# Three steps of the H chunks placed anew, where the weight products of a decoder layer go over to its tile loop

## The chip, the cores and the metric

One Trainium2 chip; the kernel uses 1 of its cores. The metric is the device time of one execution in microseconds, as the median over runs. A core has TensorE (PE, with PEld for its weight loads), VectorE (DVE), ScalarE (ACT), GpSimd (POOL) and SyncE (SP), each with an instruction stream of its own; they wait for one another by semaphores. PE writes to PSUM, 8 banks of 128 partitions by 512 fp32 numbers.

## What is computed

A pre-norm decoder layer over 4 by 512 rows of 256 numbers (in the attention the axis of 4 is time, 512 the batch). Cut to what matters:

```python
def reference(x, ctx_1024, ...):
    x = x + _L0_attn_ref(_layernorm(x), ...)
    x = x + _L0_xattn_ref(_layernorm(x), ctx_1024, ctx_1024, ...)
    return x + _L0_ffn_ref(_layernorm(x), ...)

def _L0_xattn_ref(queries, keys, values, Wq, bq, Wk, bk, Wv, bv, Wo, bo):
    q = (queries @ Wq + bq).reshape(bs, nq, H, D_KEY).transpose(0, 2, 1, 3)
    k = (keys @ Wk + bk).reshape(bs, nk, H, D_KEY).transpose(0, 2, 1, 3)
    v = (values @ Wv + bv).reshape(bs, nk, H, D_VALUE).transpose(0, 2, 1, 3)
    att = jnp.einsum('bhqd,bhkd->bhqk', q, k) / np.sqrt(D_KEY)
    att = jax.nn.softmax(att, axis=-1)
    out = jnp.einsum('bhqk,bhkd->bhqd', att, v)
    return out.transpose(0, 2, 1, 3).reshape(bs, nq, H * D_VALUE) @ Wo + bo
```

The first attention is over 4 time steps with distances as logits; the feed-forward layer picks 256 rows for each of 8 experts. The change concerns the second one, the cross attention: 16 heads of 64, against 64 context rows for each of 4 batch entries.

## The kernel before

The rows are 16 tiles of 128. Part 1 does the first attention in 4 blocks (j = 0 to 3: T, q, M, y are its products) and, mixed into it, the weights of the cross attention. These are folded: G = Wq k^T, so that the scores of a tile are xn2 G (16 heads by 64 context rows are 1024 columns, two banks), and H = v Wo, so that the output is P H. Both are built in 8 chunks c of two heads each: `KV_product(c)` on PE and `KV_evac(c)` on ACT give k and v, `G_product(c)` and `H_product(c)` the products. fp32 numbers are split in a high part, rounded to fp32r by ACT (`G_hi`, `H_hi`), and the rest as a low part (`G_lo`, `H_lo`), and each later product is three products (`product3`, lines L1008 to L1010). The low part of G is made by DVE (`low_parts`, L612), that of H chunks 0 to 5 by DVE too (`dve_H`, L984); H chunks 6 and 7 are copied out by ACT as `H_raw` (L969) and subtracted by POOL (`pool_H`, L976).

Part 2 is a pipeline over the 16 tiles, steps k from -3 on: in a step PE transposes the normalised rows of tile k + 3 (`row_transposes`, L1018), makes the scores of tile k + 2 (two halves, banks 0 and 1 for even tiles, 2 and 3 for odd ones), transposes the probabilities of tile k (L1049) and multiplies them with H. DVE splits the transposed rows (`xT_low`, L1040), takes maxima (L1400) and subtracts them (L1409), sums (L1380) and splits the transposed probabilities (`PT_low`, L1367); ACT does the exponential (L1222) and the high parts; POOL scales by the sums. Part 3 and 4 are the choice of rows and the experts.

The order on each engine is written out by hand. H chunks 5, 6 and 7 come within the first steps of part 2 (`run_steps`): on PE chunks 5 and 6 ahead of step -3, chunk 7 ahead of step 0; on ACT chunk 5 ahead of step -3, chunks 6 and 7 ahead of an exponential; on DVE chunk 5 by a table of its own, `H_BEFORE_LOW`, as the first thing of part 2. Each engine takes its instructions in that order.

Which PSUM bank a product writes is set by tables (`G_BANKS`, `H_BANKS`), and from the list `turns` each product learns what must have been read out of its bank before: `bank_free` waits for the last reader of the product that had the bank ahead of it. Chunk 5 has banks 4 and 7, chunk 7 banks 5 and 7:

```python
        def H_turns(c):
            by, n = (H_ready, c) if c < BY_POOL else (H_raw_ready, c - BY_POOL)
            return [(f"H{c}{m}", H_BANKS[c][m], by, 2 * n + m + 1) for m in range(2)]
...
        H_BEFORE = ((5, 6), (), (), (7,))
        H_BEFORE_ACT, H_BEFORE_EXP = ((5,), (), (), ()), {-2: 6, -1: 7}
        H_BEFORE_LOW = ((5,), (), (), ())
```

So H7's second half, in bank 7, waits until `H_ready` counts 12, which is the low part of the second half of chunk 5; H7 waits for both of its banks before its first product.

Of the kernel before, what the change touches and what calls it, by code (L numbers as in the profile page):

```python
# [13 lines left out]
def build_program(nc, A, out):  # L14
# [108 lines left out]
    with ctx:  # L123
# [137 lines left out]


        G_BANKS = (5, 5, 5, 5, 5, 5, 5, 2)
        H_BANKS = ((2, 3), (2, 3), (2, 3), (2, 3), (2, 3), (4, 7), (2, 5), (5, 7))

        def KV_turns(c):
            return [(f"KV{c}", 4, V_ready, c + 1)]
# [177 lines left out]
        def act_part1(act):  # L445
# [61 lines left out]
            def G_evac(c):  # L507

                for h in range(2):
                    ps = bank_full(act, f"G{c}{h}")  # L510
                    a.activation(of_head(G_hi, c, h), by_chunk(ps), ACT.Copy, scale=DK ** -0.5).then_inc(G_hi_ready, 1)
# [61 lines left out]
            KV_evac(5)  # L573
            H_high(1)
            G_evac(4)
            H_high(2)
            KV_evac(6)
            mixT_evac(3)
            H_high(3)
            G_evac(5)  # L580
# [171 lines left out]
        def pe_part1(pe):  # L752
# [146 lines left out]
            KV_product(5)  # L899
            H_product(1)  # L900
            G_product(4)
            H_product(2)
            KV_product(6)
            mix_transpose(3)
            H_product(3)
            y_product(3)
# [15 lines left out]

        H_BEFORE = ((5, 6), (), (), (7,))
        H_BEFORE_ACT, H_BEFORE_EXP = ((5,), (), (), ()), {-2: 6, -1: 7}
        H_BEFORE_LOW = ((5,), (), (), ())

        def run_steps(step, H_chunk, H_before=H_BEFORE):

# [48 lines left out]
                                    ALU.subtract).then_inc(H_late_ready, 1)  # L977

        def dve_H(dve):
            def H_chunk(c):  # L980
                for m in range(2):
                    ps = bank_full(dve, f"H{c}{m}")
                    dve.wait_ge(H_hi_ready, 2 * c + m + 1)
                    nc.vector.tensor_tensor(H_lo[:, m::2, c], v3(ps[:], 2), raw(H_hi[:, m::2, c]),  # L984
                                            ALU.subtract).then_inc(H_ready, 1)
            return H_chunk
# [18 lines left out]
        def product3(out_ps, hi, lo, rhs_hi, rhs_lo, first, last_one):  # L1005

            t = nc.tensor
            t.matmul(out_ps, hi, rhs_hi, start=first, stop=False)  # L1008
            t.matmul(out_ps, hi, rhs_lo, start=False, stop=False)  # L1009
            return t.matmul(out_ps, lo, rhs_hi, start=False, stop=last_one)  # L1010

        def row_transposes(pe, n, ps):

# [67 lines left out]
        def pe_step(pe, k):  # L1081
            t = nc.tensor
            nxt, new, cur, old = k + LEAD_T, k + LEAD, k, k + (-LAG)
            if k is STEPS[1]:
                for by, count in last_of_part1:
                    pe.wait_ge(by, count)

            def transposes_of_first_tile(g):
                pe.wait_ge(*last[4 + g])
                if g == 0:  # L1090
                    pe.wait_ge(first_prob_ready, 1)
                else:
                    pe.wait_ge(prob_ready, 1)
                prob_transposes(0, g)

            if cur.within(NT) and cur.n > 0:
                n = cur.n
                pe.wait_ge(PT_ready, 2 * n)
                for g in range(2):
                    pe.wait_ge(prob_ready, n + 1)  # L1100
                    prob_transposes(n, g)
            if nxt.within(NT) and nxt.n > 0:
                mm = row_transposes(pe, nxt.n, banks[6])
            if old.within(NT):
                if not nxt.within(NT):
                    pe.wait_ge(xT_ready, NT)
                mm = x2_transposes(pe, old.n)
            if k is not STEPS[0]:
                mm.then_inc(T_full, 1)
            if new.within(NT):  # L1110
                s, n, b = new.slot, new.n, new.group
                pe.wait_ge(xT_ready, n + 1)
                wait(pe, shifted, n - 1)
                for g in range(2):
                    if n < 2:
                        pe.wait_ge(*last[2 * s + g])
                    cols = slice(g * 512, (g + 1) * 512)
                    for m in range(MC):
                        mm = product3(sc(s)[g][:], xT_hi[:, s, m], xT_lo[:, s, m], G_hi[:, m, b, cols],
                                      G_lo[:, m, b, cols], m == 0, m == MC - 1)  # L1120
                    if n == 0 and g == 0:
                        mm.then_inc(first_scores_full, 1)
                    if g == 1:
                        mm.then_inc(scores_full, 1)
                    if n == LEAD:
                        transposes_of_first_tile(g)
            if cur.within(NT):
                n = cur.n
                wait(pe, x2_ready, n)
                if n == 0:  # L1130
                    pe.wait_ge(*last[7])
                    pe.wait_ge(H_ready, 2 * BY_POOL)
                if n in (0, NJ):
                    pe.wait_ge(H_late_ready, NC - BY_POOL + n // NJ)
                for g in range(2):
                    pe.wait_ge(PT_ready, 2 * n + g + 1)
                    mm = out_product(banks[7], n, range(4 * g, 4 * g + 4))
            if old.within(NT):
                mm = logits_product(pe, old.n)
            if cur.within(NT):  # L1140
                mm.then_inc(out_full, 1)
# [55 lines left out]
        def act_step(act, k, H_chunk):  # L1197
            a = nc.scalar
            ahead, nxt, new, cur, old = k + LEAD_T + 1, k + LEAD_T, k + LEAD, k, k + (-LAG)
            if cur.within(NT):  # L1200
                PT_high(act, cur.n, (1,) if cur.n == 0 else (0, 1))
            if old.within(NT):
                x2T_evac(act, old.n)
            if nxt.within(NT) and nxt.n > 0 and nxt.n != 2:
                xT_high(act, nxt.n, banks[6])
            if ahead.within(NT) and ahead.n > 1 and ahead.n != 3:
                rows2(act, ahead.n)
            for nth in halves_at(k):
                W_high(act, nth)
            if old.within(NT):  # L1210
                xn3_row(act, old.n)
            if new.within(NT):
                s, n = new.slot, new.n
                if k in H_STEPS and k.n in H_BEFORE_EXP:
                    H_chunk(H_BEFORE_EXP[k.n])
                if n == 0:
                    xT_high(act, 2, banks[6])
                    rows2(act, 3)
                if n == 1:
                    PT_high(act, 0, (0,))  # L1220
                act.wait_ge(shifted, n + 1)
                a.activation(prob[:, s], prob[:, s], ACT.Exp).then_inc(exp_ready, 1)  # L1222
# [147 lines left out]
        def dve_step(dve, k, order, H_chunk):  # L1370
# [4 lines left out]
                add_out(dve, n, banks[7])  # L1375
            if nxt.n == 2:
                xT_low(dve, 2, banks[6])
            if normed.within(NT):
                dve.wait_ge(exp_ready, normed.n + 1)
                last = v.tensor_reduce(sums[:, normed.slot], prob[:, normed.slot], AX.X, ALU.add)  # L1380
# [8 lines left out]
            if cur.within(NT):  # L1389
                PT_low(dve, cur.n, (1,) if cur.n == 0 else (0, 1))  # L1390
            if nxt.within(NT) and nxt.n > 0 and nxt.n != 2:
                xT_low(dve, nxt.n, banks[6])
            if new.within(NT):
                s, n = new.slot, new.n
                wait(dve, PT_full, 2 * (n - 1))
                head_banks = lambda g: (slice(8 * g, 8 * g + 8), v3(sc(s)[g][:], 8))

                def maxima(g):
                    hs, ps = head_banks(g)
                    v.tensor_reduce(mx[:, s, hs], ps, AX.X, ALU.max).then_inc(max_ready, 1)  # L1400

                def shift(g):
                    hs, ps = head_banks(g)
                    dve.wait_ge(max_ready, 2 * n + g + 1)
                    pairs = lambda ap: ap.rearrange("p (a h) k -> p a h k", h=2)
                    shifted_to = pairs(prob[:, s, hs])
                    if new.group % 2:
                        shifted_to = shifted_to[:, :, ::-1]
                    return v.tensor_tensor(shifted_to, pairs(ps),  # L1409
                                           pairs(mx[:, s, hs].unsqueeze(2).to_broadcast([P, 8, CK])), ALU.subtract)  # L1410

                if n == 0:
                    dve.wait_ge(first_scores_full, 1)
                    maxima(0)
                    shift(0)
                    dve.wait_ge(scores_full, 1)
                    maxima(1)
                else:
                    dve.wait_ge(scores_full, n + 1)
                    maxima(0)  # L1420
                    maxima(1)
                    shift(0)
                ins = shift(1)
                ins.then_inc(shifted, 1)
                if n == 1:
                    PT_low(dve, 0, (0,))

        def dve_drain(dve, order):
# [720 lines left out]
```

## Time and profile before

| | |
|---|---|
| median of 3 runs | 345.98 us (345.63 to 346.8) |
| the profiled execution | 345.0 us, span of its trace 342.9 us |
| granted clock of TensorE, mean | 0.964 of 2.4 GHz |
| busy share of the span | PE 92%, PEld 82%, DVE 84%, ACT 55%, POOL 60% |
| part 1 ends, part 2 begins | at about 84 us |
| the tile loop | to about 205 us |

All views of the trace count microseconds from the start of the span. In the timeline a row is a run of like instructions: its start, the time from there to the end of the last, the engine, the line, the operation, out<-in, shapes and the count, and in brackets the idle time of the engine just before, with what ended it. Matmuls of one accumulation overlap, so their times add up to more than the stretch they take.

### The profile page before, as it was taken

How to read it: one execution, taken by the hardware profiler on the slowest of the kernel's cores; microseconds unless marked ns; L12 is line 12 of the kernel's file. 1: busy time of each engine (PE TensorE's matmuls, PEld its weight loads, DVE VectorE, ACT ScalarE, POOL GpSimd, SP SyncE). 2: the span in 40 equal slices, each digit the busy share in tenths (PEclk: the TensorE clock that was granted, in tenths of full speed). 3: DMA queues.
4: the chain of work that ended last, by engine and by line, in shares of the span. 5: the costliest groups of instructions: out<-in, count | busy, mean ns of one | idle time of the engine just before them, and what ended most of it. 6: DMA issues, size and time to landing. Idle time of an engine off the chain costs nothing.

```text
span 342.9 us, 6258 instructions
## 1 busy us (share of the span) xinstructions
PE 316.6 (92%) x2218; PEld 279.6 (82%) x2218; DVE 287.9 (84%) x662; ACT 189.7 (55%) x376; POOL 204.4 (60%) x262
## 2 busy tenths in 40 slices
PE   7998998898999999999999984369999999999995
PEld 7877786675788999999999983258999998999995
DVE  2899899988889988788888788778798899899973
ACT  2677566348756465666664564782417557552430
POOL 3688897860774558887888865606056516624344
PEclk9999999999999999999999996559999999999999
DMA  8970000000000407225141619301158758603222
GB/s 249 364 284 1 2 0 0 2 0 1 2 2 15 138 18 216 65 91 164 53 138 38 193 38 302 139 1 47 20 187 242 198 216 228 172 17 61 33 31 48
DMA packets 23998, 34.40 MB, mean 100 GB/s; under 512 B 1800, under 2 KB 20448, under 8 KB 23840
## 3 DMA queue, kind: packets, MB, share of 16 engines
q1 hardware_dynamic: 20112, 29.36, 25.5%
q0 software_dynamic: 3024, 4.33, 6.9%
q10 hardware_dynamic: 832, 0.32, 0.5%
q8 instruction: 18, 0.29, 0.4%
q14 instruction: 12, 0.10, 0.1%
HBM read 27.71 MB, written 6.29 MB: 99 GB/s over the span
## 4 chain that ended last, share of the span: by engine, by line
PE 68%; DVE 14%; POOL 8%; ACT 4%; issue 4%; POOLq 0%; ACTq 0%; DVEq 0%
PE bank L1008 8%; PE bank L1010 8%; PE bank L1009 8%; PE bank L1868 6%; PE q_banks L1008 4%; PE q_banks L1010 4%; PE q_banks L1009 4%; PE bank L1049 4%; PE bank L1869 3%; PE bank L787 2%; POOL acc L422 2%; PE q_banks L1705 2%; ACT signs L1661 2%; PE bank L825 1%; PE q_banks L954 1%
## 5 line engine op out<-in xcount | busy, mean ns | idle before, releaser
L1960 POOL DMA_INDIRECT out_x<-ybuf,idx x15 | 24.8, 1652 | 41.3 <-DVE ybuf L1986 39.2
L1868 PE MATMUL bank<-W,h_hi 128*128 128x512 f32 x112 | 40.8, 405 | 0.1
L1008 PE MATMUL bank<-H,PT_hi 128*128 128x256 f32 x128 | 36.7, 286 | 0.8 <-DVE PT_lo L1367 0.7
L1010 PE MATMUL bank<-H,PT_lo 128*128 128x256 f32 x128 | 36.2, 283 | 0.0
L1009 PE MATMUL bank<-H,PT_hi 128*128 128x256 f32 x128 | 36.2, 283 | 0.0
L1222 ACT ACTIVATE prob<-prob 128x1024 f32<-128x1024 f32 x16 | 16.9, 1058 | 33.1 <-DVE prob L1409 33.1
L1898 ACT ACTIVATE hbuf<-bank,b_cols 128x256 f32<-128x256 f32 x32 | 13.4, 471 | 36.9 <-PE bank L1010 36.9
L1869 PE MATMUL bank<-W,h_lo 128*128 128x256 f32 x112 | 31.4, 280 | 0.0
L1264 POOL TENSOR_TENSOR prob<-prob,rsum 128x1024 f32<-128x1024 f32 (+1 forms) x16 | 28.7, 1796 | 1.3 <-DVE rsum L1386 1.3
L1921 POOL DMA_INDIRECT xg<-xn_rows,idx x16 | 19.6, 1226 | 16.5 <-DVE idx L2019 12.5
L1008 PEld LDWEIGHTS bank<-H,PT_hi 128*128 128x128 f32 x128 | 24.5, 191 | 1.9 <-DVE PT_lo L1367 0.9
L1868 PEld LDWEIGHTS bank<-W,h_hi 128*128 128x128 f32 x112 | 21.1, 189 | 5.1 <-DVE h_lo L2076 0.4
L1009 PEld LDWEIGHTS bank<-H,PT_hi 128*128 128x128 f32 x128 | 24.5, 191 | 0.5
L1010 PEld LDWEIGHTS bank<-H,PT_lo 128*128 128x128 f32 x128 | 24.5, 191 | 0.0
L2076 DVE TENSOR_TENSOR h_lo<-hbuf,h_hi 128x512 fp32r<-128x512 f32 x32 | 22.2, 694 | 1.1
L1367 DVE TENSOR_TENSOR PT_lo<-bank,PT_hi 128x512 fp32r<-128x512 f32 x32 | 20.1, 667 | 1.5 <-ACT PT_hi L1181 1.5
L1380 DVE TENSOR_REDUCE sums<-prob 128x16 f32<-128x1024 f32 x15 | 18.3, 1220 | 3.5 <-ACT prob L1222 2.4
L1869 PEld LDWEIGHTS bank<-W,h_lo 128*128 128x128 f32 x112 | 21.2, 189 | 0.0
L1898 ACT ACTIVATE hbuf<-q_banks,b_cols 128x256 f32<-128x256 f32 x32 | 13.5, 472 | 11.3 <-PE q_banks L1010 7.9
L2074 DVE CAST h_hi<-hbuf 128x512 fp32r<-128x512 f32 x32 | 14.2, 442 | 6.3 <-ACT hbuf L1898 6.3
L1247 POOL TENSOR_TENSOR rstd<-mv,eps_col 128x1 f32<-128x1 f32 x16 | 3.0, 190 | 27.4 <-DVE mv L1388 24.4
L1181 ACT ACTIVATE PT_hi<-bank 128x512 fp32r<-128x512 f32 x32 | 17.5, 595 | 2.2 <-PE bank L1049 1.3
(314 smaller groups left out, 1101.3 us busy)
## 6 DMA issues: line engine op xcount, KB each, us to landing
W_raw<-in_L_ffn_W SPq DMA_DIRECT2D x8, 1024.0 KB, 5.2
W_in<-in_L_ffn_W SPq DMA_DIRECT2D x8, 1024.0 KB, 5.8
X<-in_x SPq DMA_DIRECT2D x4, 512.0 KB, 7.0
xn_rows<-xn SPq DMA_DIRECT2D x16, 128.0 KB, 1.8
out_x<-X SPq DMA_DIRECT2D x4, 512.0 KB, 3.7
Wq<-in_L_xattn_Wq SPq DMA_DIRECT2D x1, 1024.0 KB, 11.3
Wk<-in_L_xattn_Wk SPq DMA_DIRECT2D x1, 1024.0 KB, 12.9
Wv<-in_L_xattn_Wv SPq DMA_DIRECT2D x1, 1024.0 KB, 14.2
```

What stands on the lines that cost most here:

```text
L1008: t.matmul(out_ps, hi, rhs_hi, start=first, stop=False)
L1009: t.matmul(out_ps, hi, rhs_lo, start=False, stop=False)
L1010: return t.matmul(out_ps, lo, rhs_hi, start=False, stop=last_one)
L1264: ins = g.tensor_tensor(prob[:, s, hs], prob[:, s, hs], rsum[:, s, hs].unsqueeze(2).to_broadcast([P, heads, CK]), ALU.mult)
L1367: nc.vector.tensor_tensor(PT_lo[:, n % 2, c], v3(banks[4 + g][:], 4), raw(PT_hi[:, n % 2, c]), ALU.subtract).then_inc(PT_ready, 1)
L1380: last = v.tensor_reduce(sums[:, normed.slot], prob[:, normed.slot], AX.X, ALU.add)
L1868: t.matmul(v3(banks[6 + h][:], 2), h_hi[:, f, hs], W2[:, f, :, p], start=f == 0, stop=False)
L1869: mm = t.matmul(banks[6 + h][:, 0:D], h_lo[:, f, hs], W2_hi[:, p, f], start=False, stop=f == FC - 1)
L1898: ins = a.activation(hbuf[:, g % 2, f % 2], banks[g][:, (f % 2) * CAP:(f % 2 + 1) * CAP], ACT.Gelu_apprx_tanh, bias=b1_cols[:, e * FC + f: ...
L1921: g.indirect_dma_start(xg[:, s, h], None, xn3_dram, bass.IndirectOffsetOnAxis(ap=idx[:, e, h:h + 1], axis=0), bounds_check=last_row, oob_i ...
L1960: g.indirect_dma_start(out_flat, bass.IndirectOffsetOnAxis(ap=idx[:, e, h:h + 1], axis=0), ybuf[:, h], None, bounds_check=last_row, oob_is ...
L2076: v.tensor_tensor(h_lo[:, fs], hbuf[:, g_ % 2], raw(h_hi[:, fs]), ALU.subtract).then_inc(h_ready, 1)
```

## The change

It does three things.

- `KV_product(6)` on PE and `KV_evac(6)` on ACT stand ahead of H chunk 2 instead of behind it.
- H chunk 6 is written to banks 5 and 6 instead of 2 and 5. Bank 6 was that of the transposed rows: tile 1's now go to bank 1 (`row_bank`), with a wait ahead of the second half of tile 0's scores, which are written to bank 1, for its low part; those of tiles 2 and 3 wait for what was in bank 6 to be read out.
- DVE no longer does the low parts of H chunk 5 as a pair at the start of part 2: the first half comes behind xT_low of tile 2, in step -1, the second half behind the subtraction of tile 1 in the same step.

```diff
--- before.py
+++ after.py
@@ -261,7 +261,7 @@
 
 
         G_BANKS = (5, 5, 5, 5, 5, 5, 5, 2)
-        H_BANKS = ((2, 3), (2, 3), (2, 3), (2, 3), (2, 3), (4, 7), (2, 5), (5, 7))
+        H_BANKS = ((2, 3), (2, 3), (2, 3), (2, 3), (2, 3), (4, 7), (5, 6), (5, 7))
 
         def KV_turns(c):
             return [(f"KV{c}", 4, V_ready, c + 1)]
@@ -573,8 +573,8 @@
             KV_evac(5)
             H_high(1)
             G_evac(4)
+            KV_evac(6)
             H_high(2)
-            KV_evac(6)
             mixT_evac(3)
             H_high(3)
             G_evac(5)
@@ -899,8 +899,8 @@
             KV_product(5)
             H_product(1)
             G_product(4)
+            KV_product(6)
             H_product(2)
-            KV_product(6)
             mix_transpose(3)
             H_product(3)
             y_product(3)
@@ -922,7 +922,7 @@
 
         H_BEFORE = ((5, 6), (), (), (7,))
         H_BEFORE_ACT, H_BEFORE_EXP = ((5,), (), (), ()), {-2: 6, -1: 7}
-        H_BEFORE_LOW = ((5,), (), (), ())
+        H_BEFORE_LOW = ((), (), (), ())
 
         def run_steps(step, H_chunk, H_before=H_BEFORE):
 
@@ -977,8 +977,8 @@
                                     ALU.subtract).then_inc(H_late_ready, 1)
 
         def dve_H(dve):
-            def H_chunk(c):
-                for m in range(2):
+            def H_chunk(c, parts=range(2)):
+                for m in parts:
                     ps = bank_full(dve, f"H{c}{m}")
                     dve.wait_ge(H_hi_ready, 2 * c + m + 1)
                     nc.vector.tensor_tensor(H_lo[:, m::2, c], v3(ps[:], 2), raw(H_hi[:, m::2, c]),
@@ -1009,6 +1009,10 @@
             t.matmul(out_ps, hi, rhs_lo, start=False, stop=False)
             return t.matmul(out_ps, lo, rhs_hi, start=False, stop=last_one)
 
+        def row_bank(n):
+
+            return banks[n] if n < 2 else banks[6]
+
         def row_transposes(pe, n, ps):
 
             pe.wait_ge(xn2_ready, n + 1)
@@ -1100,7 +1104,9 @@
                     pe.wait_ge(prob_ready, n + 1)
                     prob_transposes(n, g)
             if nxt.within(NT) and nxt.n > 0:
-                mm = row_transposes(pe, nxt.n, banks[6])
+                if nxt.n in (2, 3):
+                    pe.wait_ge(*last[6])
+                mm = row_transposes(pe, nxt.n, row_bank(nxt.n))
             if old.within(NT):
                 if not nxt.within(NT):
                     pe.wait_ge(xT_ready, NT)
@@ -1114,6 +1120,8 @@
                 for g in range(2):
                     if n < 2:
                         pe.wait_ge(*last[2 * s + g])
+                    if n == 0 and g == 1:
+                        pe.wait_ge(xT_ready, 2)
                     cols = slice(g * 512, (g + 1) * 512)
                     for m in range(MC):
                         mm = product3(sc(s)[g][:], xT_hi[:, s, m], xT_lo[:, s, m], G_hi[:, m, b, cols],
@@ -1202,7 +1210,7 @@
             if old.within(NT):
                 x2T_evac(act, old.n)
             if nxt.within(NT) and nxt.n > 0 and nxt.n != 2:
-                xT_high(act, nxt.n, banks[6])
+                xT_high(act, nxt.n, row_bank(nxt.n))
             if ahead.within(NT) and ahead.n > 1 and ahead.n != 3:
                 rows2(act, ahead.n)
             for nth in halves_at(k):
@@ -1375,6 +1383,7 @@
                 add_out(dve, n, banks[7])
             if nxt.n == 2:
                 xT_low(dve, 2, banks[6])
+                H_chunk(5, (0,))
             if normed.within(NT):
                 dve.wait_ge(exp_ready, normed.n + 1)
                 last = v.tensor_reduce(sums[:, normed.slot], prob[:, normed.slot], AX.X, ALU.add)
@@ -1389,7 +1398,7 @@
             if cur.within(NT):
                 PT_low(dve, cur.n, (1,) if cur.n == 0 else (0, 1))
             if nxt.within(NT) and nxt.n > 0 and nxt.n != 2:
-                xT_low(dve, nxt.n, banks[6])
+                xT_low(dve, nxt.n, row_bank(nxt.n))
             if new.within(NT):
                 s, n = new.slot, new.n
                 wait(dve, PT_full, 2 * (n - 1))
@@ -1423,6 +1432,7 @@
                 ins = shift(1)
                 ins.then_inc(shifted, 1)
                 if n == 1:
+                    H_chunk(5, (1,))
                     PT_low(dve, 0, (0,))
 
         def dve_drain(dve, order):
```

The first place is DVE, at the start of part 2. `xT_lo` are the low parts of a tile's transposed rows, `mx` and the `prob` rows behind it the maxima and the subtraction of a tile's softmax, `H` the low part of H chunk 5 (full4 is its first half, full7 its second). Before:

```order
L1040 TENSOR_TENSOR xT_lo<-bank,xT_hi 128x256 [waits xT_hi_ready]
L604 BN_AGGR mv<-stats 128x2 x4
L984 TENSOR_TENSOR H<-bank,H 128x2x256 [waits H_hi_ready,full4]
L984 TENSOR_TENSOR H<-bank,H 128x2x256 [waits H_hi_ready,full7]
L1040 TENSOR_TENSOR xT_lo<-bank,xT_hi 128x256 [waits xT_hi_ready]
L1400 TENSOR_REDUCE mx<-bank 128x8 [waits first_scores_full]
L1409 TENSOR_TENSOR prob<-bank,mx 128x512 [waits max_ready]
L1400 TENSOR_REDUCE mx<-bank 128x8 [waits scores_full]
L1409 TENSOR_TENSOR prob<-bank,mx 128x512 [waits max_ready]
```

and in the changed kernel, from the low part of tile 2's rows on:

```order
L1044 TENSOR_TENSOR xT_lo<-bank,xT_hi 128x256 [waits xT_hi_ready]
L984 TENSOR_TENSOR H<-bank,H 128x2x256 [waits H_hi_ready,full4]
L1389 TENSOR_REDUCE sums<-prob 128x16 [waits exp_ready]
L1395 RECIPROCAL rsum<-sums 128x16 [waits dve_order]
L1409 TENSOR_REDUCE mx<-q_banks 128x8 [waits scores_full]
L1409 TENSOR_REDUCE mx<-q_banks 128x8
L1418 TENSOR_TENSOR prob<-q_banks,mx 128x512 [waits max_ready] x2
L984 TENSOR_TENSOR H<-bank,H 128x2x256 [waits H_hi_ready,full7]
L1375 TENSOR_TENSOR PT_lo<-bank,PT_hi 128x512 [waits PT_hi_ready]
```

The pair of `H` rows that stood ahead of the low part of tile 1's rows is parted: one row ahead of the sums of tile 0, the other behind tile 1's maxima and subtraction.

The second place is PE, around H chunk 7 (the rows `bank<-Wo,V_T`), between the last score product of tile 1 and the first of tile 2. Before:

```order
L1010 MATMUL q_banks<-G_hi,xT_lo 128x512
L954 MATMUL bank<-Wo,V_T 64x256 [waits H_ready,H_raw_ready,V_ready]
L954 MATMUL bank<-Wo,V_T 64x256 x7
L1018 MATMUL bank<-ident,xn 128x128 [waits xT_ready,xn2_ready]
L1018 MATMUL bank<-ident,xn 128x128
L1008 MATMUL bank<-G_hi,xT_hi 128x512 [waits shifted,xT_ready]
```

and in the changed kernel:

```order
L1010 MATMUL q_banks<-G_hi,xT_lo 128x512
L954 MATMUL bank<-Wo,V_T 64x256 [waits H_ready,H_raw_ready,V_ready]
L954 MATMUL bank<-Wo,V_T 64x256 x7
L1022 MATMUL bank<-ident,xn 128x128 [waits xT_ready,xn2_ready,H_raw_ready]
L1022 MATMUL bank<-ident,xn 128x128
L1008 MATMUL bank<-G_hi,xT_hi 128x512 [waits shifted,xT_ready]
```

H7 stands where it stood and waits for the same three semaphores; only tile 3's transposes have a wait more.

The third place is PE, from H chunk 5 over H chunk 6 (`Wo,V_T`) to the row transposes of tile 1 (`ident,xn`). Before:

```order
L954 MATMUL bank<-Wo,V_T 64x256 [waits V_ready,cols_ready,ones_ready]
L954 MATMUL bank<-Wo,V_T 64x256 x7
L954 MATMUL q_banks<-Wo,V_T 64x256 [waits G_ready,V_ready]
L954 MATMUL q_banks<-Wo,V_T 64x256
L954 MATMUL bank<-Wo,V_T 64x256 x2
L954 MATMUL q_banks<-Wo,V_T 64x256 x2
L954 MATMUL bank<-Wo,V_T 64x256 x2
L1018 MATMUL bank<-ident,xn 128x128 [waits G_ready,V_ready,cols_ready,xn2_ready,x1_ready]
L1018 MATMUL bank<-ident,xn 128x128
```

and in the changed kernel:

```order
L954 MATMUL bank<-Wo,V_T 64x256 [waits V_ready,cols_ready,ones_ready]
L954 MATMUL bank<-Wo,V_T 64x256 x7
L954 MATMUL bank<-Wo,V_T 64x256 [waits G_ready,V_ready]
L954 MATMUL bank<-Wo,V_T 64x256 x7
L1022 MATMUL bank<-ident,xn 128x128 [waits G_ready,V_ready,cols_ready,xn2_ready,x1_ready]
L1022 MATMUL bank<-ident,xn 128x128
```

H6 no longer goes by turns to bank 5 (`bank`) and bank 2 (one of the `q_banks`); its wait for `G_ready` is now for the low parts of G chunk 6 (banks 5 and 6), not for the first half of chunk 7 (bank 2).

## Rows read from the trace of the kernel before

**Rows 1.** The page, part 4: shares of the span in the chain that ended last.

```profile
PE 68%; DVE 14%; POOL 8%; ACT 4%; issue 4%; POOLq 0%; ACTq 0%; DVEq 0%
```

**Rows 2.** The windows, by stretch: us, busy (instructions) of PE, PEld, DVE, ACT, POOL; clock; DMA.

```profile
62.00:85.70 23.70, 21.22 (x181) 14.87 (x179) 20.64 (x54) 14.12 (x31) 10.61 (x16) 1.00 0.00 1
85.70:106.00 20.30, 19.45 (x123) 15.51 (x120) 17.51 (x35) 13.08 (x25) 14.59 (x19) 1.00 0.01 2
106.00:193.00 87.00, 87.00 (x619) 80.96 (x618) 74.49 (x144) 53.47 (x91) 64.45 (x80) 1.00 0.33 108
```

**Rows 3.** The waits of PE from 85.7 to 193: us in total, times, longest.

```profile
PE bank L1008 <- DVE PT_lo L1367: 0.7, 2, 0.5
```

**Rows 4.** The chain that ended last, 84 to 106: start, us, what.

```profile
92.02 1.02 PE bank L954 x16
```

**Rows 5.** The timeline of PE, 62 to 84: start, us, instruction [idle before <- releaser].

```profile
67.83 1.09 PE L954 MATMUL q_banks<-Wo,V_T 64*64 64x256 f32 x16 [1.38 <-DVE H L984]
68.86 1.13 PE L803 MATMUL bank<-ctxT,Wk 128*128 128x256 f32 x4
...
70.69 1.04 PE L778 MATMUL bank<-ident,acc 128*128 128x128 f32 x8
71.92 1.09 PE L954 MATMUL q_banks<-Wo,V_T 64*64 64x256 f32 x16 [0.20 <-DVE H L984]
```

**Rows 6.** The timeline of DVE, 66 to 74: the low part of H chunk 2.

```profile
70.50 1.28 DVE L984 TENSOR_TENSOR H<-q_banks,H 128x512 fp32r<-128x512 f32 x2
```

**Rows 7.** The timeline of PE, 84.5 to 93: H6, tile 1, tile 2, H7.

```profile
84.81 0.43 PE L954 MATMUL q_banks<-Wo,V_T 64*64 64x256 f32 x2 [0.86 <-issue]
...
85.84 0.44 PE L1018 MATMUL bank<-ident,xn 128*128 128x128 f32 x2
86.03 0.47 PE L1008 MATMUL bank<-G_hi,xT_hi 128*128 128x512 f32 x1
...
88.89 0.38 PE L1018 MATMUL bank<-ident,xn 128*128 128x128 f32 x2
...
91.95 1.09 PE L954 MATMUL bank<-Wo,V_T 64*64 64x256 f32 x16
```

**Rows 8.** The timeline of DVE, 82.5 to 96.5.

```profile
82.83 1.29 DVE L612 SCALAR_TENSOR_TENSOR G_lo<-bank,G_hi 128x512 fp32r<-128x512 f32 x2 [0.57 <-ACT G_hi L511]
84.03 1.28 DVE L612 SCALAR_TENSOR_TENSOR G_lo<-q_banks,G_hi 128x512 fp32r<-128x512 f32 x2
85.23 0.42 DVE L1040 TENSOR_TENSOR xT_lo<-bank,xT_hi 128x256 fp32r<-128x256 f32 x1
...
85.84 1.26 DVE L984 TENSOR_TENSOR H<-bank,H 128x512 fp32r<-128x512 f32 x2
...
87.70 0.69 DVE L1400 TENSOR_REDUCE mx<-bank 128x8 f32<-128x512 f32 x1 [0.27 <-PE bank L1010]
...
91.63 1.22 DVE L1380 TENSOR_REDUCE sums<-prob 128x16 f32<-128x1024 f32 x1 [0.80 <-ACT prob L1222]
...
94.19 1.28 DVE L1409 TENSOR_TENSOR prob<-q_banks,mx 128x512 f32<-128x512 f32 x2
95.91 0.69 DVE L1367 TENSOR_TENSOR PT_lo<-bank,PT_hi 128x512 fp32r<-128x512 f32 x1 [0.44 <-ACT PT_hi L1181]
```

**Rows 9.** The timeline of ACT, 84 to 97.

```profile
86.31 0.39 ACT L1035 ACTIVATE xT_hi<-bank 128x256 fp32r<-128x256 f32 x1 [0.33 <-PE bank L1018]
...
88.52 0.62 ACT L969 ACTIVATE H_raw<-bank 128x512 f32<-128x512 f32 x1
...
93.07 0.60 ACT L966 ACTIVATE H<-bank 128x512 fp32r<-128x512 f32 x1 [1.48 <-PE bank L954]
```

**Rows 10.** The windows of PE: us, busy (instructions), clock, DMA share, GB/s.

```profile
206.60:208.88 2.28, 1.36 (x9) 1.00 0.93 354
208.88:228.00 19.12, 7.11 (x46) 0.50 0.43 141
228.00:232.77 4.77, 4.76 (x24) 0.50 0.01 2
```

## The prediction

> **What bounds the kernel now.** I read the page first. TensorE (PE) holds 68% of the chain that ended last, DVE 14% [rows 1], so time is won or lost where PE works or waits. Next the windows: in the 87 us from 106 to 193 us PE is busy for all 87.00, and around the change, from 85.7 to 106 us, for 19.45 of 20.30 [rows 2]. A delay that PE takes ahead of 106 us therefore finds nearly no idle time to vanish in. The list of waits says the same: from 85.7 to 193 us PE's products wait 0.7 us in total for PT_lo of DVE [rows 3].
>
> Then the chain, in order of time: it runs through PE's product of H chunk 7 at 92.02 [rows 4], with PE's own work ahead of it and behind it. What delays H chunk 7 delays the end.
>
> Last the timelines of PE, DVE and ACT, for the three steps that the change moves. The reader should look at the idle time in brackets at the end of a row, and at which engine is named behind it.
>
> **K and V chunk 6 ahead of H chunk 2.** Today PE idles 1.38 us before H chunk 2, waiting for DVE's low part of H chunk 1, and only 0.20 us before H chunk 3, again waiting for DVE [rows 5]. The products of K and V chunk 6 run from 68.86 to 70.69 [rows 5], 1.83 us; ahead of H2 they fill the 1.38 us, and H2 starts about 0.4 us later, near 68.25. But H3 needs the low part of H2, which DVE starts at 70.50, with no idle time ahead of it [rows 6]: DVE is the late one there, not PE. ACT's copy of H2 comes 0.4 us later too and still lands ahead of 70.50 for its first half. So H3 stays at 71.92, the idle time only changes its place, and I take 0. Bounds: at best PE keeps all of 1.38, at worst ACT's later copy holds DVE by 0.4. Both would need DVE to have slack or to miss its slot; row 70.50 shows neither, so 0 it is.
>
> **H chunk 6 in banks 5 and 6, tile 1 transposed into bank 1.** Today H6 waits for the first half of G7's low part, which is the pair at 84.03, and starts at 84.81 after 0.86 idle [rows 7, 8]. In banks 5 and 6 it waits for G6's pair, which ends at 82.83 + 1.29 = 84.12 [rows 8], so it starts at about 84.2 and ends near 85.25. The row transposes of tile 1 still wait for the second half of G7, at 84.03 + 1.28 = 85.31, so they start at 85.40 instead of 85.84. The first score product needs xT_lo of tile 0, which ends at 85.23 + 0.42 = 85.65 [rows 8]; with the 0.09 that a signal took at 84.81 that is 85.74, against 86.03 [rows 7]. Gain at the scores of tile 0: 0.29 us.
>
> The new wait for xT_lo of tile 1 ahead of the second half of those scores costs nothing: ACT copies 0.47 us after the transposes start [rows 7, 9], near 85.9, and DVE, now free of H5, is done by 86.75, while the second half starts at 87.1. Another new wait does show: tile 2's transposes into bank 6 now follow ACT's last copy of H6. From xT_hi at 86.31 to the end of that copy at 89.14 ACT takes 2.83 us [rows 9]; begun at 85.88 that is 88.71, so the transposes start near 88.8, against 88.89 today [rows 7]. Of the 0.29 some 0.09 is left on PE. DVE's softmax of tile 0 keeps the 0.29, as its first maximum follows the first half of the scores [rows 8].
>
> **Low parts of H chunk 5 among the first steps.** This decides. Today DVE does both halves as a pair at 85.84, 1.26 us [rows 8], before PE needs anything of it. Now the first half stands behind xT_lo of tile 2, where DVE idles 0.80 us before the sums at 91.63 [rows 8]: 0.63 of work, hidden. The second half stands behind the whole softmax subtraction of tile 1. Its bank is 7, and H chunk 7 is written to banks 5 and 7: its wait for H_ready is a wait for exactly this second half. PE has no other order, so the scores of tile 2, the transposes of tile 0's probabilities and all that follows queue behind H7.
>
> When is it done? The sums start at 91.63 − 0.29 = 91.34. From there to the start of the subtraction pair is 94.19 − 91.63 = 2.56; the pair takes 1.28; the half itself 0.63 [rows 8]. That gives 95.81, and with 0.09 for the signal H7 starts at 95.90 instead of 91.95 [rows 7]: **3.95 us later**. Bounds: 4.24 if the 0.29 is not won, 3.7 if DVE's instructions overlap a little more at their joints. I take 3.95.
>
> Does any of it come back? ACT's copies of H7 follow the product at 93.07 after 1.48 idle [rows 9], the probabilities' transposes follow on PE, PT_lo waits for ACT with 0.44 idle on DVE at 95.91 [rows 8]: the chain behind H7 is fed by H7 itself, so the short waits behind it [rows 3] move with it and nothing is given back.
>
> **The clock.** PE will stand idle from about 91.9 to 95.9. Rows of before show two things. With 1.38 us of idle time before H2 the clock stayed at 1.00. But after dense work up to 206.6 there came 2.28 us in which PE was busy 1.36 us with small products, and at 208.88 the granted clock fell to 0.50, that is from 2.4 to 1.2 GHz; it stayed there until PE had worked without a gap for 4.77 us, from 228 to 232.77 [rows 10]. Four idle microseconds amid dense work have no row here. The price lies between 0 (no fall) and half of 4.77, 2.4 us, since that work would have taken half the time at the full clock; nothing excludes a smaller one, as here the clock can fall late in the gap. The fall at 208.88 came after less idling than is coming here, so I count it as falling, and take the middle, 1.2 us.
> The Trainium skill, page "TensorE: Matmul & The Clock Gate", section "HAM oscillation — how this bites in real kernels", tells of a kernel whose products wait for data between short bursts, and where each such wait puts the clock back to half, so that each burst begins slow. By that rule this term is there; by the row before H2 alone it would be 0 and the sum 1.2 us less.
>
> **Sum.** The profiled execution took 345.0 us. 345.0 + 0 + 3.95 + 1.2 = 350.15. The median of the runs shown, 345.98, stands 0.98 above that execution, so the forecast for a median is **351.1 us**, slower by 1.5%. A measurement of this kernel can tell about 0.3% (1.04 us) from no change.
>
> **Rivals.**
> *The stall without the clock's fall.* For it: PE's clock is 1.00 in all windows from 62 to 193 us [rows 2, 5]; against it: 208.88 [rows 10]. 345.98 + 3.95 = 349.9 us.
> *The stall is partly given back.* PE's waits for PT_lo, 0.7 us [rows 3], would shrink if their producers kept their old times. Against it: ACT and DVE there are fed by H7 [rows 8, 9]. 351.1 − 0.7 = 350.4 with the fall, 349.2 without.
> *H chunk 7 is not held, and the change is not slower.* The mechanism: DVE's second half of H5 is signalled before PE comes to H7. It decides at 91.9 us: DVE would have to pass the subtraction of tile 1 some 3.9 us sooner than worked out. Against it: that subtraction reads scores which PE finishes only at about 91.9 itself [rows 7], and the pair alone takes 1.28 us [rows 8]. Were it so, 0.09 to 0.29 us from H6 would be left: 345.98 − 0.2 = 345.8 us; and if DVE's slot for H2 moved up as well, so that PE kept the 1.38, 344.4.
> *The change does not do what it says.* If K and V chunk 6 fills idle time that H3 then does not wait out, the stall stands with 1.38 less: 349.7 with the fall. It is in the range.
>
> **How the numbers follow.** Stall and fall of the clock 0.62; stall alone 0.25; partly given back, by either way, 0.08; not held 0.05 (of it 0.02 faster by over 0.3%, 0.03 within). Slower 0.95, so the rest is 0.02 and 0.03. The range: its low end is the stall alone against the profiled execution with the lower bound, 345.0 + 3.7 = 348.7, taken as 348.9 since the cases near it are few; its high end the stall with the upper bounds, 345.98 + 4.24 + 2.4 = 352.6, taken as 352.5.
>
> **What would show it.** Right: in the changed kernel PE idles some 4 us before the first product of H chunk 7, named as a wait for DVE's low part of H, and DVE's second half of H5 ends just ahead of it, near 95.8; PE's idle time before H3 is about 1.6 us where that before H2 is gone; the scores of tile 0 start about 0.3 us earlier; the granted clock is under 1.00 in the windows from about 93 to 101 us, and PE is again without gaps from about 110 us on. Wrong: no idle time before H7; the clock at 1.00 throughout (the second term is 0); a fall that lasts over 5 us (it is too small); or H3 ahead of 71.9.

## The result and the profile after

| | before | changed |
|---|---|---|
| median, 6 runs each | 346.09 us (345.63 to 347.45) | 351.51 us (350.51 to 354.41) |
| a second comparison, 23 and 6 runs | 345.48 us | 351.6 us (351.49 to 353.03) |
| profiled execution, its span | 345.0, 342.9 us | 354.41, 352.4 us |

The changed kernel is slower: the ratio is 1.0176, interval 1.0144 to 1.0208; in the second comparison 1.0161, 1.0113 to 1.0209. The forecast was 351.1 in a range of 348.9 to 352.5. The ratios are not those of the medians: they are worked out from the single runs, without those more than 1.5% above the shortest of their kernel.

The profiled execution of the changed kernel was the longest of its six. Part of that has nothing to do with the change: H chunk 3 stands 2.84 us later than before (74.76 against 71.92), and H chunk 1 already 2.82 (67.00 against 64.18), because at the start PE waited 1.69 us for the load `in_L_attn_v_weight`, and its clock was at 0.50 from about 9.5 to 12.9 us, which it was not before. So I count from H3's start, in each trace: to the start of H chunk 7, and to the first product of the router's logits (line L1069 before, L1073 after, at 108.37 and 117.97).

| | H3 to H7 | H3 to first logits |
|---|---|---|
| before | 91.95 − 71.92 = 20.03 | 108.37 − 71.92 = 36.45 |
| changed | 98.83 − 74.76 = 24.07 | 117.97 − 74.76 = 43.21 |
| difference | 4.04 | 6.76 |

The page of the changed kernel: its span, and the granted clock in 40 slices.

```profile
span 352.4 us, 6259 instructions
...
PEclk9899999999969999999999999557999999999999
```

The digit 6 in the twelfth slice (96.9 to 105.7 us) stands between 9s, in a stretch that had 9s only before. The waits of PE from 85.7 to 200 us (us in total, times, longest):

```profile
PE bank L954 <- DVE H L984: 3.9, 1, 3.9
PE bank L1008 <- DVE PT_lo L1375: 0.5, 2, 0.3
PE bank L954 <- DVE G_lo L612: 0.3, 1, 0.3
```

The first row is new, a single wait of 3.9 us; the second answers to [rows 3], 0.5 for 0.7. On the timeline of PE in part 1, answering to [rows 5]:

```profile
71.13 1.09 PE L954 MATMUL q_banks<-Wo,V_T 64*64 64x256 f32 x16
...
74.76 1.09 PE L954 MATMUL q_banks<-Wo,V_T 64*64 64x256 f32 x16 [1.51 <-DVE H L984]
```

The wait before H2 (now 71.13) is gone and 1.51 us stand before H3 instead of 0.20. Then the timeline of PE around H6 and H7, answering to [rows 7]:

```profile
87.10 1.09 PE L954 MATMUL bank<-Wo,V_T 64*64 64x256 f32 x16 [0.31 <-DVE G_lo L612]
88.46 0.41 PE L1022 MATMUL bank<-ident,xn 128*128 128x128 f32 x2 [0.27 <-DVE G_lo L612]
...
91.78 0.44 PE L1022 MATMUL bank<-ident,xn 128*128 128x128 f32 x2
...
98.83 1.99 PE L954 MATMUL bank<-Wo,V_T 64*64 64x256 f32 x16 [3.86 <-DVE H L984]
```

H6 and the transposes of tile 1 wait 0.31 and 0.27 us for a low part of G, and H7 waits 3.86 us for DVE's H. What DVE does in that time, answering to [rows 8]:

```profile
93.37 0.68 DVE L984 TENSOR_TENSOR H<-bank,H 128x512 fp32r<-128x512 f32 x1
94.25 1.22 DVE L1389 TENSOR_REDUCE sums<-prob 128x16 f32<-128x1024 f32 x1 [0.20 <-ACT prob L1230]
...
96.81 1.28 DVE L1418 TENSOR_TENSOR prob<-q_banks,mx 128x512 f32<-128x512 f32 x2
98.01 0.68 DVE L984 TENSOR_TENSOR H<-bank,H 128x512 fp32r<-128x512 f32 x1
105.52 0.69 DVE L1375 TENSOR_TENSOR PT_lo<-bank,PT_hi 128x512 fp32r<-128x512 f32 x1 [6.83 <-ACT PT_hi L1189]
```

Read it from the bottom: PT_lo at 105.52 after 6.83 us of idle time, before it the second half of H5 at 98.01, which ends at 98.69; H7 starts at 98.83. Ahead of that half stand the sums at 94.25 and tile 1's subtraction at 96.81. Last, the clock, by windows of PE set at the points where it changes:

```profile
94.97:98.24 3.27, 0.00 (x1) 1.00 0.00 0
98.24:105.08 6.84, 6.25 (x30) 0.50 0.00 0
105.08:112.00 6.92, 6.38 (x47) 1.00 0.01 2
```

It is at 0.50 (1.2 GHz) for 6.84 us. It fell 0.59 us ahead of H7's start, and for the other 6.25 us PE works at that clock.

A second trace of the changed kernel (the run after_again, below) shows H7 starting 96.43 − 72.39 = 24.04 us after H3, and the clock so:

```profile
92.58:95.12 2.54, 0.02 (x1) 0.99 0.00 0
95.12:101.92 6.80, 5.49 (x27) 0.50 0.00 0
```

Here it fell 1.31 us ahead of H7's start.

### The profile page after: what moved, and what is told of

It reads as the page before. It is cut to its first block, busy times and chain, and to the rows that moved or that the text cites. A ratio compares the mean times of both kernels' runs of the same rounds, so it can differ in the third digit from the quotient of the medians.

```text
span 352.4 us, 6259 instructions
## 1 busy us (share of the span) xinstructions
PE 320.5 (91%) x2218; PEld 282.2 (80%) x2218; DVE 287.7 (82%) x662; ACT 189.7 (54%) x376; POOL 204.3 (58%) x262
## 4 chain that ended last, share of the span: by engine, by line
PE 65%; DVE 14%; POOL 8%; ACT 5%; issue 4%; DMA 3%; SPq 0%; POOLq 0%; ACTq 0%; DVEq 0%
PE bank L1008 8%; PE bank L1010 8%; PE bank L1009 8%; PE bank L1878 6%; PE bank L1053 4%; PE q_banks L1008 4%; PE q_banks L1010 3%; PE q_banks L1009 3%; PE bank L1879 3%; PE bank L787 2%; POOL acc L422 2%; DMA dif<-in_L_attn_v_weight 2%; ACT signs L1671 2%; PE bank L803 2%; PE q_banks L1715 2%
```

## The experiments

My theory: the second half of H5's low part is the last reader of bank 7, H7 waits for it, and that wait is the whole loss, in two terms: 4 us of waiting and what the clock then costs. The rivals: K and V chunk 6 or the new banks of H chunk 6 cost something of their own; the late low part costs by itself, through the work behind it on DVE; the clock costs nothing.

From each trace I take the two distances of the table above. "Rest" is what is left of the second one's growth (over 36.45) when the first one's growth (over 20.03) is taken off: what is lost behind the start of H7.

| run | median; ratio to before, interval | wait before H7 | H3 to H7 | H3 to logits | rest |
|---|---|---|---|---|---|
| e1_pair_back | 345.73; 1.001, 0.9983 to 1.0037 | none | 20.19 | 36.60 | 0.0 |
| e2_low_alone | 353.22; 1.02, 1.0144 to 1.0255 | 4.17 | 24.28 | 42.27 | 1.57 |
| e3_filled_wait | 350.61; 1.0141, 1.0096 to 1.0185 | 0.91 | 24.03 | 40.45 | 0.0 |
| e4_earlier_half | 346.85; 1.0047, 1.0025 to 1.007 | 1.43 | 21.65 | 38.07 | 0.0 |
| e10_mid_half | 350.05; 1.0124, 1.0093 to 1.0154 | 2.62 | 22.83 | 40.84 | 1.59 |
| e5_h7_banks | 346.6; 1.0034, 1.0002 to 1.0065 | none | 20.16 | 36.58 | 0.0 |
| e5_again | 346.34; 1.0018, 0.9982 to 1.0054 | none | 20.16 | 36.58 | 0.0 |
| e6_kv_alone | 345.93; 1.0003, 0.9977 to 1.0029 | none | 20.03 | 36.45 | 0.0 |
| e8_stats_later | 344.95; 0.9988, 0.9964 to 1.0013 | none | 20.16 | 36.58 | 0.0 |
| e9_kv_stats | 345.37; 0.9991, 0.9972 to 1.0011 | none | 20.02 | 36.43 | 0.0 |
| after_again | 351.6; 1.0161, 1.0113 to 1.0209 | 3.83 | 24.04 | 42.98 | 2.52 |
| the change, first trace | 351.51; 1.0176, 1.0144 to 1.0208 | 3.86 | 24.07 | 43.21 | 2.72 |

### The low parts put back, and moved alone

e1_pair_back, against the changed kernel:

```diff
-        H_BEFORE_LOW = ((), (), (), ())
+        H_BEFORE_LOW = ((5,), (), (), ())
...
                 xT_low(dve, 2, banks[6])
-                H_chunk(5, (0,))
...
                 if n == 1:
-                    H_chunk(5, (1,))
                     PT_low(dve, 0, (0,))
```

Expected: 

> The changed kernel with the low parts of H chunk 5 back as a pair at the start of part 2; the other two parts of the change stay. Theory (the wait of H chunk 7 for the second half of H5's low part is the whole loss): the idle time of 3.9 us before H7 is gone, the clock stays at 1.00 up to the end of the tile loop, and the time is that of before or 0.1 to 0.3 us less, 345.8 to 346.1. Rival (K and V chunk 6, or the banks of H chunk 6, cost something of their own): 1 us or more above before, over 347.

e2_low_alone makes the same lines, the other way round, in the kernel before. Expected: 

> The kernel before with the low parts of H chunk 5 moved as in the change, and nothing else. Theory: H chunk 7 starts 4.2 us later than before (the scores of tile 0 do not come earlier here), the clock falls in most executions, 351 to 352. Rival (the loss needs the other two parts as well): under 349.

Measured: with the pair back, the time of before; with the low parts alone, a loss as large as the change's. Its median of 353.22 lies above the 351 to 352 expected, from runs between 350.47 and 355.74; its trace loses 4.25 us up to H7 and 1.57 behind it, 5.82 in all, where the two traces of the change lose 6.76 and 6.53. The wait before H7 is 4.17 us, 0.31 longer than the 3.86 of the change: 0.21 because H7 starts later (24.28 us after H3 for 24.07), which is DVE's softmax without H6's new banks, and 0.10 because PE comes to H7 earlier (20.11 us after H3 for 20.21). So the other two parts of the change are not needed for the loss, and the first rival falls. What did not come is a gain in e1: from H3 to H7 it takes 0.16 us more than before. PE's timeline there:

```profile
87.96 0.47 PE L1008 MATMUL bank<-G_hi,xT_hi 128*128 128x512 f32 x1 [0.16 <-DVE xT_lo L1044]
...
92.50 1.09 PE L954 MATMUL bank<-Wo,V_T 64*64 64x256 f32 x16
```

Tile 1's transposes come early, but the second half of tile 0's scores waits 0.16 us for xT_lo of tile 1, which on DVE stands behind the pair again.

### The wait filled with products

e3_filled_wait, against the changed kernel:

```diff
                 if c == 0:
                     pe.wait_ge(xn3_stored, 16)
+                if c == 7:
+                    spare = bank_free("H70")
+                    for _ in range(13):
+                        t.matmul(spare[:, 0:P], ident[:], ident[:], start=True, stop=True)
```

Expected: 

> The changed kernel with 13 products of 128 columns ahead of H chunk 7, into bank 5, which H7 overwrites; they do no part of the computation and fill about 3.0 of the 3.9 us in which TensorE waits. Theory (two terms, the wait and the clock): the wait for DVE stays, H7 starts as late as in the changed kernel, but the granted clock stays at 1.00 behind it; before plus 3.9 to 4.1, 350.0 to 350.3 and with less spread than the changed kernel, some 1.3 us under it. Rival (the clock costs nothing, the wait is the whole loss): the same as the changed kernel, 351.5.

PE's timeline before H7 (the trace counts each fp32 product as two instructions):

```profile
93.45 3.06 PE L952 MATMUL bank<-ident 128*128 128x128 f32 x26
97.43 1.09 PE L958 MATMUL bank<-Wo,V_T 64*64 64x256 f32 x16 [0.91 <-DVE H L988]
```

and PE's windows:

```profile
92.00:98.00 6.00, 5.09 (x46) 1.00 0.00 0
98.00:106.00 8.00, 7.53 (x58) 1.00 0.01 2
```

H7 starts as late as in the changed kernel, 24.03 us after H3, but the clock stays at 1.00 and the rest is 0.00 instead of 2.5 to 2.7. In the traces this splits the loss: 4.0 us for the wait, the remainder for the clock, and the rival that the clock costs nothing falls. The times alone would not have told it: the median fell by 0.9 us against the change's 351.51, with six runs from 349.24 to 353.93, and the intervals of the two ratios overlap; I had expected less spread, and it did not shrink. The profiled execution, 353.93, is 8.9 us above that of before: 1.5 are there at H3 (73.40 for 71.92), 4.0 come up to the first logits, and the other 3.5 later on, in the choice of rows, where its clock came back at about 247 us (232.8 in the kernel before). The clock comes back there at other times in other traces too, at about 241.6 in the first one of the change.

### Shorter waits

e4_earlier_half and e10_mid_half place the second half earlier on DVE. Both against the changed kernel, which has it behind the subtraction:

```diff
                 else:
+                    if n == 1:
+                        H_chunk(5, (1,))          # e4
                     dve.wait_ge(scores_full, n + 1)
                     maxima(0)
                     maxima(1)
+                    if n == 1:
+                        H_chunk(5, (1,))          # e10
                     shift(0)
...
                 if n == 1:
-                    H_chunk(5, (1,))
                     PT_low(dve, 0, (0,))
```

Expected of e4: 

> The changed kernel with the second half of H chunk 5's low part ahead of tile 1's maxima instead of behind its subtraction, 1.2 + 1.3 us earlier on DVE. Theory: the wait before H chunk 7 shrinks to about 1.5 us, which is too short to bring the clock down here (1.4 us before H2 did not), so before plus 1.4 to 1.6: 347.4 to 347.7. Rival (the clock falls at any such wait): 348.5 or more. Rival (it is the position in the tile's softmax that matters, not the end of the half): no gain over the changed kernel.

Expected of e10: 

> The changed kernel with the second half of H chunk 5's low part between tile 1's maxima and its subtraction. Theory: the wait before H chunk 7 is 1.4 + 1.2 = 2.6 us, so before plus 2.6 to 2.8 us if the clock stays up, and up to 1.5 us more if it falls; it tells whether the second term needs the whole wait of 3.9 us. Rival (the second term comes with any wait over 1.4 us): 349.5 or more.

Measured: waits of 1.43 and 2.62 us, as worked out. So the position matters only by the moment at which the half is done. With 1.43 us the clock stayed at 1.00 in the trace, rest 0.00, and the ratio of 1.0047 is 1.6 us. The median of 346.85 lies under the 347.4 to 347.7 expected, which counted from a median of before of 346.0, not 345.6. With 2.62 us the clock did fall in the trace, PE's windows:

```profile
95.60:98.20 2.60, 0.01 (x1) 1.00 0.00 0
98.20:99.50 1.30, 1.27 (x19) 1.00 0.00 0
99.50:103.00 3.50, 3.50 (x13) 0.51 0.00 0
```

It fell at about 99.5, 1.3 us after H7 had begun, and the rest is 1.59. The ratio of 1.0124 is 4.3 us, 4.39 in the trace. So the second term does not need the whole wait of 3.9 us; 2.6 was enough in this execution, 1.4 was not in e4's.

### Another bank for H chunk 7

e5_h7_banks, against the changed kernel:

```diff
-        H_BANKS = ((2, 3), (2, 3), (2, 3), (2, 3), (2, 3), (4, 7), (5, 6), (5, 7))
+        H_BANKS = ((2, 3), (2, 3), (2, 3), (2, 3), (2, 3), (4, 7), (5, 6), (4, 5))
```

Expected: 

> The changed kernel with H chunk 7 in banks 4 and 5 instead of 5 and 7, nothing else: DVE's order stays as in the change, but H7 now needs the first half of H chunk 5 out of its bank, not the second. Theory: the first half is done about 0.6 us before TensorE comes to H7, so the wait and the fall of the clock are both gone though DVE does the same work in the same order; the time of before or up to 0.2 us less. Rival (the late low part itself costs, through the work behind it on DVE): 1 us or more above before.

DVE's order is the change's, row for row:

```profile
90.53 0.68 DVE L984 TENSOR_TENSOR H<-bank,H 128x512 fp32r<-128x512 f32 x1
...
95.17 0.68 DVE L984 TENSOR_TENSOR H<-bank,H 128x512 fp32r<-128x512 f32 x1
96.06 0.69 DVE L1375 TENSOR_TENSOR PT_lo<-bank,PT_hi 128x512 fp32r<-128x512 f32 x1 [0.21 <-ACT PT_hi L1189]
```

The second half still stands behind the subtraction, now at 95.17, but H7 started at 92.10, without a wait: it needs bank 4, whose reader was done at 90.53 + 0.68. So it is the bank, not the late work, that made the loss, and the rival that the late low part costs by itself falls: PT_lo at 96.06 waits for ACT, not for DVE. The time is another matter: 346.6 with six runs at 344.6 to 345.6 and six at 347.6 to 350.4, so I ran it again, expecting: 

> The kernel with H chunk 7 in banks 4 and 5 once more, as its times lay in two groups, 344.6 to 345.6 and 347.6 to 350.4, while its trace has no wait before H7. Theory (the upper group comes from the two places where executions of all these kernels differ, the loads at the start and the clock in the choice of rows): a median within 0.3 us of before this time or again two groups, and no wait before H7 in the trace. Rival (in some executions H7 does wait): a wait named as one for DVE's low part of H, and a clock under 1.00 between 92 and 106 us.

It gave 346.34, from 344.81 to 351.6, which is 0.9 above before and without a clear gap between two groups, so the times did not come out as expected; the wait did not come back. Both traces have no wait before H7 and a clock of 1.00 from 86 to 120 us, but both come from short executions (344.6 and 344.81); the kernel before has single runs up to 349.87 too, yet fewer, and e8 below, with the same banks, has only two of 12 above 346. What the long ones do differently stays open.

### K and V chunk 6, and what H3 waits for

e6_kv_alone is the kernel before with the two lines moved as in the change. Expected: 

> The kernel before with K and V chunk 6 ahead of H chunk 2, and nothing else. Theory: the 1.4 us before H2 goes, 1.5 to 1.6 us before H3 comes in its place, the start of H3 against what came ahead of it is unchanged, the same time within 0.1 us. Rival (the products fill idle time for good): 1.2 to 1.4 us less.

```profile
65.08 1.09 PE L954 MATMUL q_banks<-Wo,V_T 64*64 64x256 f32 x16
...
72.83 1.09 PE L954 MATMUL q_banks<-Wo,V_T 64*64 64x256 f32 x16 [1.50 <-DVE H L984]
```

From H1 to H3 it takes 72.83 − 65.08 = 7.75 us, 7.74 before (71.92 − 64.18 in the trace of before); the idle time went from H2 to H3 and nothing was won. To see whether DVE is what H3 waits for, e8_stats_later and e9_kv_stats take work out of DVE's way:

```diff
-            statistics2(1)
             low_parts(4)
             H_low(2)
+            statistics2(1)
```

e8 makes this edit in e5's kernel, e9 in e6's. Expected of e8: 

> The kernel of the run with H chunk 7 in banks 4 and 5, and on DVE the row statistics of block 1 behind the low part of H chunk 2 instead of ahead of G chunk 4's. Theory: DVE is what H3 waits for once K and V chunk 6 has moved, so with 1.7 us of DVE's work out of the way the low part of H2 is bound by ACT's copy of it, and H3 starts some 0.5 to 0.6 us earlier against what comes ahead; 0.5 to 0.8 us less than before, about 344.9. Rival (H3 has another bound): no gain over the run with banks 4 and 5.

Expected of e9: 

> The kernel before with K and V chunk 6 ahead of H chunk 2 and the row statistics of block 1 behind the low part of H chunk 2 on DVE; banks and low parts of H chunk 5 as before. Theory: H3 starts 0.35 us earlier against what comes ahead, as with the other banks, and from H3 to H7 it takes the 20.03 us of before, not the 20.16 of the changed banks: 0.3 to 0.4 us less than before, about 0.1%. Rival (the banks' change is what brings the gain): the same as before.

DVE in e8:

```profile
67.59 1.28 DVE L612 SCALAR_TENSOR_TENSOR G_lo<-bank,G_hi 128x512 fp32r<-128x512 f32 x2
70.12 1.29 DVE L984 TENSOR_TENSOR H<-q_banks,H 128x512 fp32r<-128x512 f32 x2 [1.24 <-ACT H L966]
```

Now DVE waits 1.24 us for ACT's copy of H2, so the bound has gone over to ACT. From H1 to H3 it takes 7.39 us in both, 0.35 less than before; I had expected 0.5 to 0.6 of the first. In e9 all of the 0.35 arrives at the first logits product (H3 to logits 36.43), in e8 0.13 of it is lost again (36.58). The medians, 344.95 and 345.37, are below before by 0.1%, within their intervals: shown in the trace, not in the time. No version of the change beats the kernel before by what a measurement can tell.

### The changed kernel once more

after_again is the changed kernel itself. Expected: 

> The changed kernel once more, for a second trace of the fall of the clock. Theory: the wait before H7 is 3.9 us again, H7 starts 24.1 us after H3 as in the first trace, and the time at the lower clock differs from the 6.8 us of the first trace; the sum of both is 4 to 7 us. Rival (the wait itself varies): H3 to H7 differs by more than 0.2 us.

The wait is the same to 0.03 us, and so, against what I had expected, is the time at the lower clock, 6.80 us, to 0.04. It does vary between the kernels: about 3.4 us in e2 and e10 (rest 1.57 and 1.59) against 6.8 in the change (2.52 and 2.72).

## Why the prediction was right, and where it missed

- **The wait before H chunk 7**, forecast as 3.95 us: measured 4.04 and 4.01 from H3 on. The chain of durations held: the sums started at 94.25 − 2.84 = 91.41 (forecast 91.34), the half ended at 98.69 − 2.84 = 95.85 (95.81), H7 started at 95.99 (95.90).
- **The clock**, forecast as a fall that costs 1.2 us, between 0 and 2.4: the fall came, but this term was mis-sized. It cost 2.72 and 2.52 us, above my upper end. I had taken the 4.77 us of unbroken work ahead of the rise at 232.77 [rows 10] as the longest time at the lower clock; here it lasted 6.84 and 6.80 us, 6.25 and 5.49 of them work, and a fall of over 5 us was the sign that I had named for a term too small. It also came later than I had it: 98.24 to 105.08 is 95.40 to 102.24 in the time of before, where I had 93 to 101. That the wait brought it is shown: with the wait filled the clock stayed at 1.00 (e3), with the wait left it fell to 0.50.
The Trainium skill, page "TensorE: Matmul & The Clock Gate", section "HAM oscillation — how this bites in real kernels", describes products that wait for data between bursts and start each next burst at half the clock. The traces with waits of 2.62 to 4.17 us agree; that with 1.43 us (e4), where the clock stayed at 1.00, does not show it.
- **K and V chunk 6**, forecast as 0: 7.75 for 7.74 us from H1 to H3 (e6).
- **H chunk 6's banks**, forecast as 0.09 us won on PE and 0.29 for DVE's softmax of tile 0. DVE's share came, about 0.22 (sums at 91.41 for 91.63). The scores of tile 0 began 0.21 us earlier (88.66 − 2.84 = 85.82 for 86.03), not 0.29, and behind them PE does not win, it loses: H3 to H7 grows by 0.13 us in e5 and e8, 0.16 in e1. The step that failed is the start of tile 1's transposes, which I put at 85.40, 0.09 us behind G7's low part:

```profile
86.87 1.28 DVE L612 SCALAR_TENSOR_TENSOR G_lo<-q_banks,G_hi 128x512 fp32r<-128x512 f32 x2
```

That part ended as forecast, at 88.15 − 2.84 = 85.31, but the transposes (88.46, shown above) began only at 85.62, 0.31 us behind it; why is open. ACT's copy of tile 1's rows follows them by 0.45 us, and all of ACT's copies behind it are late with it:

```profile
88.91 0.39 ACT L1039 ACTIVATE xT_hi<-bank 128x256 fp32r<-128x256 f32 x1
...
91.11 0.61 ACT L969 ACTIVATE H_raw<-bank 128x512 f32<-128x512 f32 x1
```

The copy began at 88.91 − 2.84 = 86.07 (forecast 85.88), ACT's last copy of H6 ended at 91.72 − 2.84 = 88.88 (forecast 88.71), and tile 2's transposes followed it at 91.78 − 2.84 = 88.94, later than the 88.89 of before. The scores of tile 1 came 0.19 us behind them, 0.13 in the kernel before, so they began 0.11 us later (89.13 for 89.02). The second half of tile 0's scores, which I had put at 87.1, would have been 87.50 − 0.29 = 87.21; nothing hung on it.
- **Nothing is given back behind H7**: nearly so. PE's waits for PT_lo are 0.5 us where they were 0.7, while with the clock up (e3) the rest is 0.00.
- The median stood lower than the traces would have it: 4.0 and 2.5 to 2.7 make 6.5 to 6.8, while the medians grew by 5.4 and 6.1. The runs of 350.5 to 350.8 in the first comparison have no trace, so whether the clock stayed up in them is not shown. That the forecast of 351.1 came within 0.5 us of both medians is therefore in part luck: the clock's term was 1.3 to 1.5 us too small against the traces, and the medians grew 1.3 and 0.4 us less than the traces, for a reason that is not shown.

## What to carry to other kernels

Before a reader of a PSUM bank is moved later, ask which product takes the bank next and when it comes: here a subtraction of 0.6 us, moved 8.7 us later on its own engine (its end from 87.10 to 95.85 in the time of before), into a slot where that engine idled, held TensorE, which sets the time here, for 4.0 us, and one entry in the table of banks took the wait away. A wait on TensorE amid dense work can have a second price: the wait of 3.9 us cost 4.0, and 2.5 to 2.7 more through the clock, while one of 1.4 us (e4) cost only itself. Filling idle time ahead of one wait wins nothing while the next wait has the same cause; see first which engine is late there.

## What the runs showed of the hardware that I had not expected

The clock fell also after a wait of 2.62 us (e10), and fell when work had already resumed: 1.3 us after H7's start there, in e2 at about 97.8, 0.6 us after H7's start at 97.20. In these two, where the clock fell with PE already at work, it stayed low for some 3.4 us, at a price of 1.6 us; in both traces of the changed kernel it fell 0.59 and 1.31 us ahead of H7's start, while PE still waited, stayed low for 6.8 us and cost 2.5 to 2.7. With 1.43 us of waiting (e4), and with 13 small products in the wait (e3), it did not fall in the traces at hand; each is one execution.

A shorter wait was enough elsewhere: at the start of the first trace of the changed kernel the clock fell after a wait of 1.69 us for a load, while after waits of 1.53 us (e3) and 1.57 us (e9) for the same load it stayed at 1.00. These too are one execution each, and no bound follows from them. PE's timeline there in the changed kernel, and its windows, with the clock at 0.50 from about 9.5 to 12.9 us:

```profile
6.53 0.66 PE L832 MATMUL bank<-ident,dif 128*128 128x128 f32 x4 [0.18 <-DMA dif<-in_L_attn_out_w]
8.87 1.48 PE L840 MATMUL bank<-wqa,dif 128*128 128x128 f32 x8 [1.69 <-DMA dif<-in_L_attn_v_weight]
```

```profile
8.00:10.00 2.00, 1.13 (x8) 0.87 1.14 306
10.00:12.00 2.00, 2.00 (x11) 0.50 1.03 313
12.00:14.00 2.00, 2.00 (x14) 0.77 1.08 400
```
